# Last-stage sums moved to TensorE, routed rows sent behind the last triangle, result loads split over two queues

### What is the reference?

```python
h = layernorm(x) * (1 + ca) + sa            # x: 4 x 1024 x 128, f32
x = x + ga * attention(h)                   # causal, 16 heads of 8, low-rank q and k; bias o_b inside
h = layernorm(x) * (1 + cb) + sb
scores = sigmoid(h @ gate_w + bias)         # 4096 tokens, 8 experts, best 2 kept and normalised -> w
up = einsum('th,ehi->tei', xf, up_w) + up_b
eo = einsum('tei,eih->teh', gelu(up), down_w) + down_b
combined = einsum('teh,te->th', eo * 0.1, w)
shared = (gelu(xf @ sw_up + sb_up) @ sw_down + sb_down) * 0.1
out = shared + combined
out = out / (max(abs(out), axis=-1) + 1e-06)
return x + gb * out
```

### Which lines change?

Three things move. The bias of the last eight residual tiles is added earlier, during the second head group of the last batch, and VectorE waits for that instead. Behind the last triangle GpSimd at once sends tiles 4 to 7, then does the first power, sends tiles 8 and 9, does the second power, and sends the rest; SyncE's wait for the sends stands behind its first register load. In the last stage TensorE copies the shared output of all 8 chunks into 8 banks by a product with the identity, adds both ranks' rows of each chunk on top when they are loaded, VectorE takes maxima from the bank, ScalarE scales all four tiles out of it, and VectorE multiplies by the gate and adds the residual; ScalarE's queue issues the loads of rank 1.

```diff
+SENT_FIRST = (8, 10)
+BIAS_AT = [(1, 2, 0), (1, 5, 0)]
...
-            sp.wait_ge(rows_sent, 16 * 2 * NT)
...
+                if isinstance(j, int) and (j, k) == (0, 0):
+                    sp.wait_ge(rows_sent, 16 * 2 * NT)
...
-                for r in range(2):
-                    sp.dma_start(routed[:, r, 4 * c:4 * c + 4, :], res[:, r, 4 * c:4 * c + 4, :])\
-                      .then_inc(results_loaded[c], 16)
+                sp.dma_start(routed[:, 0, 4 * c:4 * c + 4, :], res[:, 0, 4 * c:4 * c + 4, :])\
+                  .then_inc(results_loaded[c], 16)
...
+                        if last and s[1:] in BIAS_AT:
+                            pool.wait_ge(norm_done, 2 * B)
+                            xc = x_sb[:, bass.ds(TT * b + 4 * BIAS_AT.index(s[1:]), 4), :]
+                            pool.tensor_tensor(xc, xc, obg[:, bass.ds(b, 1), :].broadcast_to([P, 4, D]), ALU.add)\
+                                .then_inc(last_biased, 1)
...
+            for n in range(len(SEND_AT), SENT_FIRST[0]):
+                dispatch_tile(n)
             pool.wait_ge(turn_free, BATCH_TURNS)
-            for c in range(2):
-                fetch(B - 1, c, 1, 4 * B)
             make_dest(2)
-            dispatch(0)
             rstd2(0)
+            for n in range(SENT_FIRST[0], SENT_FIRST[1]):
+                dispatch_tile(n)
             rstd2(1)
-            for c in range(1, NC):
-                dispatch(c)
+            for n in range(SENT_FIRST[1], NT):
+                dispatch_tile(n)
...
-            for m in range(NC + 1):
-                if m < NC:
-                    pool.wait_ge(results_loaded[m], 32)
-                    a = acc[:, 4 * m:4 * m + 4, :]
-                    pool.tensor_tensor(a, a, routed[:, 0, 4 * m:4 * m + 4, :], ALU.add).then_inc(rank0_added, 1)
-                if m >= 1:
-                    n = m - 1
-                    pool.wait_ge(summed, n + 1)
-                    pool.tensor_tensor(fin[:, n, :, :], acc[:, 4 * n:4 * n + 4, :],
-                                       gates[:, 1, n // 2:n // 2 + 1, :].broadcast_to([P, 4, D]), ALU.mult)\
-                        .then_inc(gated, 1)
...
+            for c in range(NC):
+                act.dma_start(routed[:, 1, 4 * c:4 * c + 4, :], res[:, 1, 4 * c:4 * c + 4, :])\
+                   .then_inc(results_loaded[c], 16)
             for m in range(NC):
                 act.wait_ge(inverted, m + 1)
-                act.wait_ge(gated, m + 1)
-                for t in range(2, 4):
-                    ins = act.activation(fin[:, m, t, :], fin[:, m, t, :], ACT.Copy, scale=amax_inv[:, m % 2, t:t + 1])
+                for t in range(4):
+                    ins = act.activation(fin[:, m, t, :], ps[m][:, D * t:D * t + D], ACT.Copy,
+                                         scale=amax_inv[:, m % 2, t:t + 1])
                 ins.then_inc(scaled, 1)
...
+            pe.wait_ge(slot_weighted, NS + 2)
+            for m in range(NC):
+                mm(ps[m][:, :], ident[:, :], acc[:, 4 * m:4 * m + 4, :].rearrange("p n d -> p (n d)"),
+                   start=True, stop=False)
+            for m in range(NC):
+                pe.wait_ge(results_loaded[m], 32)
+                for r in range(2):
+                    last = mm(ps[m][:, :], ident[:, :],
+                              routed[:, r, 4 * m:4 * m + 4, :].rearrange("p n d -> p (n d)"),
+                              start=False, stop=(r == 1))
+                last.then_inc(summed, 1)
...
-                    dve.wait_ge(rank0_added, m + 1)
-                    sums = acc[:, 4 * m:4 * m + 4, :]
-                    dve.tensor_tensor(sums, sums, routed[:, 1, 4 * m:4 * m + 4, :], ALU.add).then_inc(summed, 1)
                     dve.wait_ge(summed, m + 1)
-                    dve.tensor_reduce(amax[:, cc, :], sums, AX.X, ALU.max, apply_absolute_value=True)\
-                        .then_inc(fin_step, 1)
+                    dve.tensor_reduce(amax[:, cc, :], ps[m][:, :].rearrange("p (n d) -> p n d", n=4), AX.X, ALU.max,
+                                      apply_absolute_value=True).then_inc(fin_step, 1)
...
+                    dve.wait_ge(scaled, m)
+                    dve.tensor_tensor(fin[:, n, :, :], fin[:, n, :, :],
+                                      gates[:, 1, n // 2:n // 2 + 1, :].broadcast_to([P, 4, D]), ALU.mult)\
+                        .then_inc(gated, 1)
                     dve.wait_ge(gated, m)
-                    dve.tensor_tensor(fin[:, n, 0:2, :], fin[:, n, 0:2, :],
-                                      amax_inv[:, cc, 0:2].unsqueeze(2).broadcast_to([P, 2, D]), ALU.mult)\
-                        .then_inc(scaled_here, 1)
-                    dve.wait_ge(scaled_here, m)
-                    dve.wait_ge(scaled, m)
                     dve.tensor_tensor(fin[:, n, :, :], fin[:, n, :, :], x_sb[:, 4 * n:4 * n + 4, :], ALU.add)\
                         .then_inc(fin_done, 1)
```

More of the change, by code:

```diff
@@ L528, in adaln_block @@
         y_fetched = sem("y_fetched")
+        last_biased = sem("last_biased")
         var2_step = sem("var2_step")
@@ L577, in adaln_block @@
         summed = sem("summed")
-        rank0_added = sem("rank0_added")
         scaled = sem("scaled")
-        scaled_here = sem("scaled_here")
         gated = sem("gated")
@@ L865, in rstd2 @@
                 pool.tensor_tensor(rs2[:, c, :], rs2[:, c, :], mhalf[:, :], ALU.pow).then_inc(last_rstd, 1)
[L867 to L871, removed]
             def dispatch_tile(n):
@@ L1118, in _ @@
             slot_tiles(act, step)
+            res = result_dram.rearrange("(r n p) d -> p r n d", r=2, p=P)
+            for k in range(SCHUNK):
+                act.wait_ge(results_sent[k], 16 * ST * ((NS + SCHUNK - 1 - k) // SCHUNK))
+            for c in range(NC):
+                act.dma_start(routed[:, 1, 4 * c:4 * c + 4, :], res[:, 1, 4 * c:4 * c + 4, :])\
+                   .then_inc(results_loaded[c], 16)
             for m in range(NC):
                 act.wait_ge(inverted, m + 1)
-                act.wait_ge(gated, m + 1)
-                for t in range(2, 4):
-                    ins = act.activation(fin[:, m, t, :], fin[:, m, t, :], ACT.Copy, scale=amax_inv[:, m % 2, t:t + 1])
+                for t in range(4):
+                    ins = act.activation(fin[:, m, t, :], ps[m][:, D * t:D * t + D], ACT.Copy,
+                                         scale=amax_inv[:, m % 2, t:t + 1])
                 ins.then_inc(scaled, 1)
@@ L1518, in add_residual @@
                 dve.wait_ge(turn_filled, t + 1)
-                dve.wait_ge(y_fetched, 2 * (2 * b + c) + 2 - (c + 1 if at_end else 0))
+                if at_end:
+                    dve.wait_ge(last_biased, c + 1)
+                else:
+                    dve.wait_ge(y_fetched, 2 * (2 * b + c) + 2)
                 xc = x_sb[:, bass.ds(TT * b + 4 * c, 4), :].rearrange("p n d -> p (n d)")
@@ L1807, in _ @@
             for m in range(NC + 1):
+                cc = m % 2
                 if m < NC:
-                    cc = m % 2
-                    dve.wait_ge(rank0_added, m + 1)
-                    sums = acc[:, 4 * m:4 * m + 4, :]
-                    dve.tensor_tensor(sums, sums, routed[:, 1, 4 * m:4 * m + 4, :], ALU.add).then_inc(summed, 1)
                     dve.wait_ge(summed, m + 1)
-                    dve.tensor_reduce(amax[:, cc, :], sums, AX.X, ALU.max, apply_absolute_value=True)\
-                        .then_inc(fin_step, 1)
+                    dve.tensor_reduce(amax[:, cc, :], ps[m][:, :].rearrange("p (n d) -> p n d", n=4), AX.X, ALU.max,
+                                      apply_absolute_value=True).then_inc(fin_step, 1)
                     dve.wait_ge(fin_step, 2 * m + 1)
@@ L1822, in _ @@
                 if m >= 1:
-                    n, cc = m - 1, (m - 1) % 2
-                    dve.wait_ge(gated, m)
-                    dve.tensor_tensor(fin[:, n, 0:2, :], fin[:, n, 0:2, :],
-                                      amax_inv[:, cc, 0:2].unsqueeze(2).broadcast_to([P, 2, D]), ALU.mult)\
-                        .then_inc(scaled_here, 1)
-                    dve.wait_ge(scaled_here, m)
-                    dve.wait_ge(scaled, m)
+                    n = m - 1
+                    dve.wait_ge(scaled, m)
+                    dve.tensor_tensor(fin[:, n, :, :], fin[:, n, :, :],
+                                      gates[:, 1, n // 2:n // 2 + 1, :].broadcast_to([P, 4, D]), ALU.mult)\
+                        .then_inc(gated, 1)
+                    dve.wait_ge(gated, m)
                     dve.tensor_tensor(fin[:, n, :, :], fin[:, n, :, :], x_sb[:, 4 * n:4 * n + 4, :], ALU.add)\
```

### What does the profiler show before the change?

One profiled execution on the slowest core, in us unless ns is written; L12 is line 12 of the kernel. 1 busy time (PEld: TensorE's weight loads), 2 busy tenths in 40 slices (PEclk: granted clock), 3 DMA queues, 4 the chain that ended last, 5 costly groups with the idle time before them and its releaser, 6 DMA issues.

```text
span 909.4 us, 17808 instructions
## 1 busy us (share of the span) xinstructions
PE 782.3 (86%) x5402; PEld 463.2 (51%) x5402; DVE 571.8 (63%) x1259; ACT 476.5 (52%) x978; POOL 375.9 (41%) x504
## 2 busy tenths in 40 slices
PE   4639999999899997999999999987998699999800
PEld 4413444444344553344454555333776599999800
DVE  3259877777877795777797887872250144444357
ACT  0300666756766663666666665665453355555401
POOL 2200234221352444243354543254777255555553
PEclk9955799999999999799999999989999699999955
DMA  5161422453222543122453000042111122222172
GB/s 107 36 172 43 134 70 66 119 155 101 76 68 77 153 130 92 50 60 78 132 144 94 16 2 3 1 133 102 51 53 54 46 72 65 71 68 76 30 205 72
DMA packets 87410, 74.41 MB, mean 82 GB/s; under 512 B 10080, under 2 KB 81515, under 8 KB 84898
## 3 DMA queue, kind: packets, MB, share of 16 engines
q1 hardware_dynamic: 80386, 63.83, 25.3%
q0 software_dynamic: 4544, 8.47, 2.9%
q10 hardware_dynamic: 2400, 1.11, 0.7%
HBM read 36.88 MB, written 36.93 MB: 81 GB/s over the span
## 4 chain that ended last, share of the span: by engine, by line
PE 72%; DVE 7%; ACT 6%; DMA 5%; issue 4%; POOL 3%; SPq 1%; ACTq 1%; DVEq 0%; POOLq 0%
PE bank L1183 15%; PE bank L1292 14%; PE bank L1276 12%; PE bank L1384 8%; PE bank L1402 7%; ACT probs L1042 4%; PE bank L1187 3%; POOL routed_rows L884 3%; DMA QK<-qk_parts 2%; PE bank L1330 2%; PE bank L1158 2%; PE bank L1340 2%; PE bank L1302 2%; PE bank L1376 1%; DMA probs<-in_kb 1%
## 5 line engine op out<-in xcount | busy, mean ns | idle before, releaser
L1508 DVE TENSOR_REDUCE rowmax<-bank 128x1 f32<-128x512 f32 (+3 forms) x608 | 363.4, 656 | 111.9 <-PE bank L1187 67.8
L1042 ACT ACTIVATE probs<-bank 128x512 f32<-128x512 f32 (+1 forms) x608 | 301.0, 594 | 113.0 <-PE bank L1276 111.3
L1183 PE MATMUL bank<-QK 72*128 72x512 bf16 (+3 forms) x768 | 223.2, 350 | 19.1 <-DMA QK<-qk_parts 18.3
L1276 PE MATMUL bank<-QK 75*128 75x512 bf16 (+3 forms) x768 | 211.4, 338 | 18.8 <-ACT probs L1042 10.5
L1292 PE MATMUL bank<-probs,vg 128*32 128x512 f32 (+3 forms) x1536 | 149.8, 507 | 1.5 <-POOL probs L913 1.5
L913 POOL TENSOR_SCALAR_AFFINE_SELECT probs<-probs 128x512 f32<-128x512 f32 x128 | 82.3, 653 | 134.8 <-ACT probs L1042 124.9
L1183 PEld LDWEIGHTS bank<-QK 72*128 72x128 bf16 x768 | 69.0, 100 | 132.5 <-DVE rowmax L1508 55.7
L1276 PEld LDWEIGHTS bank<-QK 75*128 75x128 bf16 x768 | 72.5, 101 | 101.2 <-ACT probs L1042 61.5
L958 POOL DMA_INDIRECT routed_results<-QK x78 | 76.7, 983 | 81.5 <-DVE QK L1796 68.3
L1187 PE MATMUL bank<-maskb,identb 128*128 128x128 bf16 (+2 forms) x352 | 90.9, 258 | 0.0
L850 POOL TENSOR_SCALAR gparts<-gmax 128x32 bf16<-128x32 f32 x16 | 4.7, 293 | 192.4 <-DVE gmax L1515 192.4
(11 more groups left out here) (191 smaller groups left out, 790.4 us busy)
## 6 DMA issues: line engine op xcount, KB each, us to landing
routed_rows<-empty_row SPq DMA_DIRECT2D x48, 390.0 KB, 4.2
QK<-qk_parts SPq DMA_DIRECT2D x96, 192.0 KB
qk_parts<-parts SPq DMA_DIRECT2D x16, 384.0 KB, 2.7
QK<-routed_rows SPq DMA_DIRECT2D x39, 130.0 KB, 2.2
QK<-routed_results SPq DMA_DIRECT2D x16, 256.0 KB, 5.2
v_all<-in_down_w SPq DMA_DIRECT2D x8, 256.0 KB, 4.9
probs<-in_up_w SPq DMA_DIRECT2D x1, 2048.0 KB, 7.7
out<-QK SPq DMA_DIRECT2D x8, 256.0 KB, 2.3
```

The lines of the kernel that those rows point to most:

```text
L1042: act.activation(pr4[:, u % PR, h:h + pack(w), 0:w], exp_bank[XBANK[nx][0]][:, 0:w * pack(w)].rearrange("p (h t) -> p h t", h=pack(w)), AC ...
L1183: m = mm(bank[:, w * n:w * n + w], QS4[0:KA, q % NG, h0 + n, P * i:P * i + P], KS4[0:KA, q % NG, h0 + n, c0:c0 + w], start=n == 0 or not d ...
L1276: m = mm(exp_bank[bank][:, w * n:w * n + w], KS4[0:KB, q, h + n, P * j:P * j + P], QS4[0:KB, q, h + n, t0:t0 + w], start=True, stop=True)
L1508: dve.tensor_reduce(rowmax[:, q % 2, h0:h0 + nh, i, c0 // CH], row_bank[RBANK[NR * (q % NG) + f][0]][:, 0:w * nh].rearrange("p (h s) -> p ...
```

### How long did it take before?

| what | us |
|---|---|
| median of 3 runs (range) | 914.65 (910.97 to 914.98) |
| profiled execution, its own time | 911.14 |
| span of its trace | 909.4 |
| TensorE / VectorE / ScalarE / GpSimd busy | 782.3 / 571.8 / 476.5 / 375.9 |
| indirect sends of routed rows, mean of one (L884, 64) | 0.996 |
| last stage, mean of one of 8: GpSimd L971, L975 | 1.339, 1.261 |
| last stage, mean of one of 8: VectorE L1812, L1814, L1817, L1821, L1825, L1830 | 0.801, 0.686, 0.600, 0.178, 0.998, 0.810 |
| last stage, ScalarE L1124, mean of one of 16 | 0.394 |
| 16 result loads of 256 KB, median from issue to landing | 5.2 |
| 8 stores of 256 KB, median from issue to landing | 2.3 |

### What did the forecast say?

The prediction took GpSimd's sends before the routed tiles and VectorE's pace in the last stage as the bounds. Savings of 12 us and near 10 us, together 22 to 23 us, gave 892 us, range 885 to 900 us.

### Did it help?

Run time went down by 2.9%.

The changed kernel takes 886.25 us (median of 4 runs, 883.68 to 895.07) against 913.55 us before (median of 4, 910.97 to 914.98): a ratio of 0.9714, with a 95% interval of 0.9651 to 0.9778. That is inside the forecast range of 885 to 900 us, near its fast end.

The account below looks back on a forecast made before the run.

Parts of the forecast that it names:

- both of its sums: Predicted savings: 12 us from GpSimd's earlier sends before the routed tiles, and near 10 us from VectorE's last stage.
- GpSimd's row of sends sets the start of the routed tiles: After the last triangle: TensorE idles 11.83 us for routed rows; filling GpSimd's gap ends the sends near 696.5, 11.5 us earlier.
- its terms, 71.5 and 2.5: GpSimd after the last triangle: 56 sends take about 71.5 us, two powers and an index fill about 2.5 us.
- This sum is 12 us: Sends part: TensorE's 11.8 us wait almost closes and a first group at half clock is spared; 12 us in all.
- products at half clock: TensorE's first group at the routed tiles no longer runs at half clock, saving 1 to 1.5 us.
- The two bias adds leave the gap ahead of the row of sends: GpSimd between last triangle and sends: eight sends (about 10.1 us) and four more fill the gap; the adds leave it, unpriced.
- the sum, half the scaling and their waits leave VectorE: Last stage: VectorE keeps maximum, small add, reciprocal, gate and residual, so a chunk takes 2.6 us instead of 4.17.
- The sum built on it: Last stage: about 7 x 1.55 us less 1.5 us for a longer first chunk, near 10 us saved.
- TensorE's sums keep up: Last stage: TensorE's two products take 1.7 us a chunk and loads about 1.8, so VectorE still sets the pace.
- the way in which the time was to end on the other side: Early adds delay a triangle, TensorE's clock halves in the last stage, sends gain nothing: 916 us; chance of slower 0.01.
- The second load queue gains little: Result loads in the last stage: a second queue gains little, as the loads already fill the DMA engines.

### Why was the prediction right, and where its reasons were not?

The kernel became faster by 27.3 us in the medians, 886.25 us against 913.55 us, where 892 us with a range of 885 to 900 was forecast. The time came out 5.8 us below the forecast, as both of its sums, 12 and 10 us, were larger in the profiles: 14.5 and 11.7 us. The main cause has two parts of about equal size, and each was run alone against a kernel before of 911.32 us. GpSimd's sends of routed rows begin at once behind the last triangle, which takes away TensorE's idle time of 11.83 us ahead of the routed tiles (14.6 us in the stretch up to the first down-product; 895.10 us with this part alone). And GpSimd no longer computes in the last stage, which frees VectorE from waiting for it and from a sum (12.2 us in the last stage; 895.25 us with this part alone).

- *GpSimd's row of sends sets the start of the routed tiles, and filling its waits takes 11.5 us off the end of the row.* Right. The forecast had the last send end 74.3 us behind the last triangle (696.5 - 622.2; its terms, 71.5 and 2.5, give 74.0), and it ended 74.3 us behind it, against 85.7 before. The two powers, now behind sends, come 1.7 and 3.8 us later and delay nobody, as was forecast: TensorE's two groups of transposes of the tiles that are normalised with them begin 20.6 and 29.4 us behind the last triangle both before and after, with no idle time in front of them.
- *This sum is 12 us.* It was mis-sized: it measured 14.5 us. The first transposes of routed rows begin 12.0 us earlier behind the last triangle (78.2 us instead of 90.2), so the idle time by itself gave the whole sum; the forecast's own terms, 11.5 us and 1 to 1.5 us for products at half clock, give 12.5 to 13, and it closed at 12. The clock was granted at 0.50 (1.2 GHz) from 705 to 715 us before, behind an idle stretch, and at 1.00 (2.4 GHz) from 710 to 715 us after. Two transposes took 0.69 us before and 0.38 after, and four up-products 3.62 us before and 1.89 after. From the first transposes to the first down-product it was 7.5 us before and 5.0 after, so this term was 2.5 us.
- *The two bias adds leave the gap ahead of the row of sends.* The forecast gave this no price of its own and missed what it is worth; the adds took 2.5 us of GpSimd's time before. Moved ahead alone they save nothing (97.5 us from the last triangle to the first down-product, against 97.8). But they may not stand behind the first eight sends: then VectorE's residual add waits 8.93 us for them, TensorE idles 6.29 us, and that stretch takes 91.2 us instead of the 83.2 with the adds moved ahead. Their place is worth 8.0 us, as a condition of the other move.
- *In the last stage the sum, half the scaling and their waits leave VectorE, so its period falls from 4.17 to 2.6 us a chunk.* The size was near (2.31 us). The sum built on it, 7 times 1.55 less 1.5, is 9.4 and was closed at 10; the stage gained 11.7. But this is the step whose reason failed: it puts the gain down to the operations that leave VectorE, and most of it came from waits that GpSimd caused. With the same new last stage and GpSimd kept at 16 operations that nobody reads, the period was 4.58 us while it worked and the last stage took 44.5 us, against 35.5 with GpSimd silent and 47.2 before. So 9.0 of the 11.7 us come from GpSimd's silence, and only 2.7 from the operations that left VectorE, net of a longer first chunk. The steady chunks before give a like share: the small add took 0.60 us instead of 0.16 and the scaling 1.36 instead of 0.40, 1.4 us of waits out of the 1.86 us that the period fell. VectorE's own time says the same: 32.6 us of it in the 8 chunks before, 29.1 with GpSimd kept busy, 19.0 after, so that about 10 of the 13.6 us that went are waits inside operations. The forecast used 0.2 us for a small add that took 0.60 before, and so had the right number without having named what shortens it.
- *TensorE's sums keep up.* Right after the first chunk, whose maximum began 13.1 us behind the last weighting of a routed tile instead of 11.0. That is 2.0 us, where 1.5 were forecast. The sums began 0.7 us later than GpSimd's first sum before (9.7 us behind that weighting instead of 9.0), and they took 3.4 us up to the maximum, where the two adds before took 2.0. In these sums TensorE's granted clock was 0.50 (1.2 GHz) from 868 to 870 us, behind a wait of 2.5 us for the first loads, and 1.00 (2.4 GHz) from 871 us on. From the third chunk on VectorE was never idle. Neither part of the way in which the time was to end on the other side came: the clock did not stay at half in the last stage, and the early adds held up no triangle, as three other kernels with them end the last triangle at 619.6 to 621.8 us, against 622.2 before.
- *The second load queue gains little.* Right: with all loads on one queue the last stage took 35.1 us, against 35.5 with two, since the DMA engines moved about 290 GB/s either way. The first chunk's maximum even began 1.4 us earlier with one queue. The Trainium skill (DMA: Bandwidth & Descriptors, section Issuing engines are not separate DMA queues) says that transfers started by several engines run on the same 16 DMA engines and interleave, and that only the time to initiate them is saved; the trace agrees, as each load took 8.3 to 9.3 us to land from two queues and 5.1 from one.

What stays open: the whole kernel with one load queue measured 881.36 us (ratio 0.9654) and with two 886.25 (ratio 0.9714), not side by side and with overlapping intervals. The kernel before differed by 2.2 us between the two sets of runs, and the last stage explains 0.4 us. The attention ahead of it ended between 617.3 and 631.9 us in the eight profiles, with stretches in which TensorE's granted clock was lower; what sets these was not tried. SyncE's later wait for the sends went with the new order of sends in every run and was not measured by itself.

### What carries over to other kernels?

Where an engine becomes the bottleneck with a long row of issues, look for its waits ahead of that row: issues that are ready belong into them, provided that nothing short which others wait for ends up behind them (two bias adds behind eight sends cost 8.0 us here). When an operation's mean time in one stage is several times that of the same shape elsewhere (a 128x4 add of 600 ns against 163), it may be waiting inside its span, and moving the other engine's work away can be worth more than moving its own. Count by stretches between common events when executions differ in a part that the change does not touch.

### What did the runs show of the hardware?

In these traces VectorE's operations that read two tiles in SBUF and GpSimd's operations on SBUF took turns. With GpSimd at work, VectorE's 128x512 product took 1.62 us instead of 0.66 and the 128x4 add 0.51 instead of 0.16; GpSimd's own 1.26 us became up to 1.71. A maximum read from PSUM (0.68 us) and a reciprocal (0.18 us) were not touched. Before the change the maximum read SBUF, with one input, and took the same 0.69 us. The Trainium skill (SBUF — State Buffer, section SBUF: two separate sides) calls the port pair of the two engines an exclusive lock and no split of bandwidth, held for a whole instruction, by VectorE's operations with two SBUF inputs among others; the trace agrees with it in each of these operations.

A wait of 2.5 us on TensorE in the last stage, ahead of the first loads, was followed by products at half rate: their weight loads stand 0.85 us apart up to 870.99 us, with a granted clock of 0.50 (1.2 GHz), and 0.43 us from there on, at 1.00 (2.4 GHz).
